# Sixteen-row units of one channel block, and early products along W, in a spectral filter of 16 images

**Profiler page.** The page is one execution under the profiler, slowest core; times in us unless marked ns, Lnnn a source line. Parts: engine busy times, 40 slices in busy tenths (PEclk is TensorE's granted clock), DMA queues, the critical chain, the costliest instruction groups (busy, mean ns, idle before and its releaser), DMA issues.

```text
span 1383.9 us, 32120 instructions
## 1 busy us (share of the span) xinstructions
PE 1180.1 (85%) x13876; PEld 777.1 (56%) x13876; DVE 923.2 (67%) x1525; ACT 316.4 (23%) x833; POOL 0.2 (0%) x4
## 2 busy tenths in 40 slices
PE   7888888988898888888888898888888888889865
PEld 3564655655565564655656565554654646556553
DVE  0476685667758576685667757577585776766677
ACT  2221312222131221322222132221322213232210
POOL 0000000000000000000000000000000000000000
PEclk9999999999999999999999999999999999999998
DMA  9969999999999999999999999999999999999949
GB/s 360 395 231 415 399 410 412 392 415 394 416 409 401 411 394 413 397 410 408 390 406 393 416 399 389 398 381 414 408 390 395 391 414 406 403 412 396 414 176 363
DMA packets 148699, 540.94 MB, mean 391 GB/s; under 512 B 16848, under 2 KB 17232, under 8 KB 148432
## 3 DMA queue, kind: packets, MB, share of 16 engines
q1 hardware_dynamic: 148560, 538.89, 97.9%
HBM read 270.39 MB, written 268.44 MB: 389 GB/s over the span
## 4 chain that ended last, share of the span: by engine, by line
PE 47%; DMA 25%; DVE 20%; ACT 4%; issue 3%; SPq 1%; DVEq 0%
PE ps L482 14%; DMA x_slots<-in_x 12%; DMA out<-x_slots 12%; DVE x_slots L720 9%; PE ps L421 7%; PE ps L463 5%; PE ps L583 5%; PE ps L534 4%; PE ps L445 3%; PE ps L439 3%; PE ps L543 2%; ACT image L651 2%; DVE spectrum L836 2%; PE ps L554 1%; PE ps L566 1%
## 5 line engine op out<-in xcount | busy, mean ns | idle before, releaser
L720 DVE TENSOR_TENSOR x_slots<-ps,x_slots 128x1024 f32<-128x1024 f32 x512 | 604.0, 1219 | 159.5 <-PE ps L482 159.5
L482 PE MATMUL ps<-room,w_out_sb 32*128 32x256 f32 x4096 | 296.8, 402 | 105.9 <-DVE x_slots L720 104.8
L421 PE MATMUL ps<-x_slots,w_in_sb 128*32 128x256 f32 x4096 | 288.9, 390 | 30.3 <-DMA x_slots<-in_x 28.8
L482 PEld LDWEIGHTS ps<-room,w_out_sb 32*128 32x128 f32 x4096 | 195.2, 185 | 193.5 <-issue 187.8
L612 ACT COPY projected<-ps 128x256 f32<-128x256 f32 x256 | 95.4, 372 | 423.3 <-PE ps L421 423.3
L421 PEld LDWEIGHTS ps<-x_slots,w_in_sb 128*32 128x32 f32 x4096 | 101.9, 109 | 141.1 <-DMA x_slots<-in_x 51.2
L445 PE MATMUL ps<-mats_sb 128*128 128x256 bf16 x1028 | 156.1, 279 | 4.3 <-DMA mats_sb<-in_mats 4.3
L463 PE MATMUL ps<-mats_sb,spectrum 128*128 128x128 f32 x1024 | 146.0, 286 | 4.6 <-DVE spectrum L836 4.6
L463 PEld LDWEIGHTS ps<-mats_sb,spectrum 128*128 128x128 f32 x1024 | 126.4, 194 | 32.3 <-issue 23.2
L713 DVE TENSOR_TENSOR image<-image,ps 128x128 f32<-128x128 f32 x128 | 50.5, 395 | 131.5 <-PE ps L439 131.4
L439 PE MATMUL ps<-mats_sb,projected 128*128 128x128 f32 x512 | 112.9, 303 | 20.1 <-ACT projected L612 17.6
(11 more groups left out here) (54 smaller groups left out, 547.2 us busy)
## 6 DMA issues: line engine op xcount, KB each, us to landing
x_slots<-in_x SPq DMA_DIRECT2D x512, 512.0 KB, 10.1
out<-x_slots SPq DMA_DIRECT2D x512, 512.0 KB, 9.6
bin_counts_sb<-in_bin_counts SPq DMA_DIRECT2D x1, 1150.5 KB, 16.8
mats_sb<-in_mats SPq DMA_DIRECT2D x1, 482.0 KB, 3.6
w_out_sb<-in_w_out_t SPq DMA_DIRECT2D x8, 16.0 KB, 10.1
theta_sb<-in_theta SPq DMA_DIRECT2D x1, 65.0 KB, 9.0
reach_sb<-in_reach SPq DMA_DIRECT2D x1, 65.0 KB, 11.0
w_in_sb<-in_w_in_t SPq DMA_DIRECT2D x1, 16.0 KB, 3.3
```

The source lines that it names most:

```text
L421: mm = nc.tensor.matmul(pj[BAND * j:BAND * j + BAND, :], w_in_sb[:, k, :], xs[:, b.slot(t), k, 2 * W * rows:2 * W * rows + 2 * W], start=( ...
L482: mm = nc.tensor.matmul(expanded[n % 3][:, bank, columns], w_out_sb[rows, e, P * k:P * k + P], y_sb[block % 4][rows, :], start=True, stop= ...
L720: nc.vector.tensor_tensor(rows, expanded[n % 3], rows, ALU.add).then_inc(added, 1)
```

**Timings so far.**

- median of 3 runs: 1384.73 us (1384.61 to 1389.16)
- profiled execution: 1385.72 us, span 1383.9 us
- TensorE busy: 1180.1 us, 85% of the span
- VectorE busy: 923.2 us, 67%
- ScalarE busy: 316.4 us, 23%
- DMA: 540.94 MB, mean 391 GB/s; 148,699 packets, 148,432 of them under 8 KB
- tile loads: 512 of 512 KB, median 10.1 us from issue to landing
- tile stores: 512 of 512 KB, median 9.6 us
- chain that ended last: PE 47%, DMA 25%, DVE 20%, ACT 4%, issue 3%

**Task.**

```python
x_proj = jnp.einsum('mc,bchw->bmhw', w_in, x)
fs = jnp.fft.fftshift(jnp.fft.fft2(x_proj, norm='ortho'), axes=(-2, -1))
mag_avg = jnp.abs(fs).mean(axis=1)
weighted = (mag_avg * high_mask).reshape(B, -1)
energy = jax.vmap(lambda w: jax.ops.segment_sum(w, bin_idx, num_segments=N_BINS))(weighted)
...
gain = jnp.where(enh > 0, jnp.float32(ALPHA), jnp.float32(1.0))
gain = gain * (1.0 - other_high) + other_high * BETA
fs_enh = fs * gain[:, None, :, :]
x_enh = jnp.fft.ifft2(jnp.fft.ifftshift(fs_enh, axes=(-2, -1)), norm='ortho').real
out = jnp.einsum('cm,bmhw->bchw', w_out, x_enh)
return x + out
```

**Change tried.** The slot holds 16 rows of one channel block instead of 8 rows of both, so that a row of a transfer has 8 KB and a transfer 1 MB. The last two units of an image are still loaded in tile halves of 512 KB (`load_late`), and the first two of an image are stored in halves. Stores and loads are spaced anew; the last stores of an image are followed by loads of the next image's units, two of them behind the third store. The next image has 2 tiles ahead of the product back along H instead of 3, with 8 more idle products there, and the expansions are spread over the tiles in another way.

The products along W of the rows that are complete once tile 11 is folded with tile 4 (tiles 4 to 11) are issued after the projections of tiles 13 and 14 (`transform_early`); those for tiles 0 to 3 and 12 to 15 follow after tile 15. Each product covers 32 rows instead of 64, and the four of a round go to four column strips. They lie in PSUM three modes to a bank, so six copies by bank replace four by group of modes, and half of the groups use a table with its bands swapped.

The diff, cut:

```diff
@@ -32,10 +32,10 @@
 BANDS = P // BAND
 PARTS = 3
-AHEAD = 3
+AHEAD = 2
 WARM_BEFORE = {8: 16}
-EXPANDS = [(s,) for s in range(9)] + [(9, 10), (11, 12), (13, 14), (15,), (), (), (), ()]
+EXPANDS = [(s,) for s in range(8)] + [(8, 9), (10, 11), (12, 13), (14, 15), (), (), (), (), ()]
 PAIRS = 2 * TILES
 BLOCKS = 8
 BLOCK_TILES = TILES // BLOCKS
...
@@ -55,12 +55,29 @@
 ORDER = [(t + i, k) for t in range(0, TILES, 2) for k in range(NK) for i in range(2)]
 ADDED = {pair: n + 1 for n, pair in enumerate(ORDER)}
-FIRST_STORES = 4
-STORES_PER_TILE = 3
-NEEDED = max(ADDED[t, k] for t in range(TILES - SPARE) for k in range(NK))
-LATE_HALVES = [(t, k) for t in range(SPARE, TILES) for k in range(NK)]
-SPARE_HALVES = [(t, k) for t in range(SPARE) for k in range(NK)]
-STORES_BETWEEN = 3
+UNITS = TILES
+FIRST_STORES = 2
+NEEDED = UNITS - SPARE
+STORES_BETWEEN = 2
+def unit_of(t, k):
+    return NK * (t // 2) + k
+def store_parts(unit):
+    return 2 if unit < 2 else 1
+BANK_MODES = 3
+HALF_BANKS = -(-M // BANK_MODES)
+ROUNDS = M // 2
+EARLY_ROUNDS = {TILES - 3: range(0, 4), TILES - 2: range(4, ROUNDS)}
+ROUNDS_FOR_BANK = [3, 4, 5, 8, 8, 8]
+BANKS_FOR_GROUP = [2, 4, 6, 6]
 HIGH_RATIO, ALPHA, BETA = 0.3, 1.2, 0.8
...
@@ -182,8 +202,8 @@
     onehot_len = sum((end - first) * (hi - lo) for first, end, lo, hi in tiers)
-    x_tiles = x.rearrange("b (k p) (t r) w -> b t p k (r w)", k=NK, r=ROWS)
-    out_tiles = out.rearrange("b (k p) (t r) w -> b t p k (r w)", k=NK, r=ROWS)
+    x_units = x.rearrange("b (k p) (u r) w -> b u k p (r w)", k=NK, r=2 * ROWS)
+    out_units = out.rearrange("b (k p) (u r) w -> b u k p (r w)", k=NK, r=2 * ROWS)
     with ExitStack() as ctx:
         def sb(name, shape, dt=F32):
...
@@ -192,7 +212,8 @@
         def sem(name):
             return ctx.enter_context(nc.semaphore(name))
-        xs = sb("x_slots", [P, SLOTS, NK, ROWS * W])
+        xs = sb("x_slots", [P, SLOTS, 2 * ROWS * W])
+        part_of = lambda t: slice(ROWS * W * (t % 2), ROWS * W * (t % 2) + ROWS * W)
         mats_sb = sb("mats_sb", [P, mats.shape[1]])
         w_in_sb = sb("w_in_sb", [P, NK, BAND])
         w_out_sb = sb("w_out_sb", [P, 2, C])
...
@@ -260,7 +281,7 @@
-        half = [ps[:, 2 * g:2 * g + 2, 0:GW] for g in range(GROUPS)]
+        half = [ps[:, m // BANK_MODES, 2 * HW_ * (m % BANK_MODES):2 * HW_ * (m % BANK_MODES) + 2 * HW_] for m in range(M)]
         back_h = [ps[:, g, :].rearrange("p (m n) -> p m n", m=MG) for g in range(GROUPS)]
         spec = [ps[:, 2 * g:2 * g + 2, 0:GW].rearrange("p c (m k) -> p c m k", m=MG) for g in range(GROUPS)]
         mag_sums = ps[:, 0, 0:HW_]
...
@@ -311,15 +333,17 @@
             def at(self, per_batch, n):
                 return per_batch * self.number + n
-            def slot(self, t):
-                return (TILES * self.number + t) % SLOTS
-            def loads(self, t):
-                return (TILES * self.number + t) // SLOTS + 1
-            def freed(self, t):
-                uses = (TILES * self.number + t) // SLOTS
-                return 16 * uses
+            def slot(self, unit):
+                return (UNITS * self.number + unit) % SLOTS
+            def loads(self, unit):
+                use = UNITS * self.number + unit
+                return sum(u % UNITS < UNITS - NK for u in range(use % SLOTS, use + 1, SLOTS))
+            def freed(self, unit):
+                use = UNITS * self.number + unit
+                return sum(16 * store_parts(u % UNITS) for u in range(use % SLOTS, use, SLOTS))
             def before(self):
                 return Batch(self.number - 1)
...
@@ -340,64 +364,79 @@
             sp.wait_ge(cleared, 1)
             sp.dma_start(w_in_sb[:, :, 0:M], w_in_t.rearrange("(k p) m -> p k m", k=NK)).then_inc(w_in_loaded, 16)
-            def load(b, t, k):
-                slot = b.slot(t)
-                if b.freed(t) > 0:
-                    sp.wait_ge(slot_free[slot][k], b.freed(t))
-                sp.dma_start(xs[:, slot, k], x_tiles[b.number, t][:, k]).then_inc(x_loaded[slot][k], 16)
-            def store(b, n):
-                t, k = ORDER[n]
-                slot = b.slot(t)
-                sp.wait_ge(added, b.at(PAIRS, n + 1))
-                sp.dma_start(out_tiles[b.number, t][:, k], xs[:, slot, k]).then_inc(slot_free[slot][k], 16)
+            def load(b, unit):
+                slot = b.slot(unit)
+                if b.freed(unit) > 0:
+                    sp.wait_ge(slot_free[slot], b.freed(unit))
+                sp.dma_start(xs[:, slot], x_units[b.number, unit // NK, unit % NK]).then_inc(x_loaded[slot], 16)
+            def load_late(b):
+                for t in (TILES - 2, TILES - 1):
+                    for k in range(NK):
+                        slot = b.slot(unit_of(t, k))
+                        if b.freed(unit_of(t, k)) > 0:
+                            sp.wait_ge(slot_free[slot], b.freed(unit_of(t, k)))
+                        sp.dma_start(xs[:, slot, part_of(t)],
+                                     x_units[b.number, t // 2, k][:, part_of(t)]).then_inc(late_loaded[t % 2][k], 16)
+            def store(b, unit):
+                slot = b.slot(unit)
+                t, k = NK * (unit // NK), unit % NK
+                if store_parts(unit) == 2:
+                    for half_tile in (t, t + 1):
+                        sp.wait_ge(added, b.at(PAIRS, ADDED[half_tile, k]))
+                        sp.dma_start(out_units[b.number, unit // NK, k][:, part_of(half_tile)],
+                                     xs[:, slot, part_of(half_tile)]).then_inc(slot_free[slot], 16)
+                else:
+                    sp.wait_ge(added, b.at(PAIRS, ADDED[t + 1, k]))
+                    sp.dma_start(out_units[b.number, unit // NK, k], xs[:, slot]).then_inc(slot_free[slot], 16)
             def step(b):
                 if b.number == 0:
-                    for t in range(TILES):
-                        for k in range(NK):
-                            load(b, t, k)
-                        if t == BANDS:
+                    for unit in range(UNITS - NK):
+                        load(b, unit)
+                        if unit == BANDS:
                             sp.wait_ge(cleared, 2)
                             for n in range(2 * BANDS):
                                 sp.dma_start(w_out_sb[M * n:M * n + M, n % 2, :], w_out_t).then_inc(tables_in, 16)
                             sp.dma_start(theta_sb[:], theta).then_inc(tables_in, 16)
                             sp.dma_start(reach_sb[:], reach).then_inc(tables_in, 16)
+                    load_late(b)
                     sp.dma_start(counts_sb[:], bin_counts).then_inc(tables_in, 16)
-                    for t, k in SPARE_HALVES:
-                        load(b.after(), t, k)
+                    for unit in range(SPARE):
+                        load(b.after(), unit)
                     return
                 issued = 0
-                for i, (t, k) in enumerate(LATE_HALVES):
-                    due = min(FIRST_STORES + STORES_PER_TILE * i // NK, NEEDED)
+                for unit in range(SPARE, UNITS - NK):
+                    due = min(FIRST_STORES + 3 * (unit - SPARE) // 2, NEEDED)
                     for n in range(issued, due):
                         store(b.before(), n)
                     issued = due
-                    load(b, t, k)
+                    load(b, unit)
+                assert issued == NEEDED
+                load_late(b)
                 spare = 0
-                for n in range(issued, PAIRS):
-                    store(b.before(), n)
-                    if b.number + 1 < B:
-                        t, k = SPARE_HALVES[spare]
-                        if n >= ADDED[TILES - SPARE + t, k] - 1 + STORES_BETWEEN:
-                            load(b.after(), t, k)
-                            spare += 1
+                for unit in range(NEEDED, UNITS):
+                    store(b.before(), unit)
+                    if b.number + 1 < B and unit - NEEDED >= STORES_BETWEEN:
+                        for n in range(2 if spare == 0 else 1):
+                            load(b.after(), spare + n)
+                        spare += 2 if spare == 0 else 1
                 if b.number + 1 < B:
-                    for t, k in SPARE_HALVES[spare:]:
-                        load(b.after(), t, k)
+                    for unit in range(spare, SPARE):
+                        load(b.after(), unit)
             batches(step)
-            for n in range(PAIRS):
-                store(Batch(B - 1), n)
+            for unit in range(UNITS):
+                store(Batch(B - 1), unit)
             for slot in range(SLOTS):
-                total = len(range(slot, B * TILES, SLOTS))
-                for k in range(NK):
-                    sp.wait_ge(slot_free[slot][k], 16 * total)
+                total = sum(store_parts(u % UNITS) for u in range(slot, B * UNITS, SLOTS))
+                sp.wait_ge(slot_free[slot], 16 * total)
         @block.tensor
...
```

(69 more changed lines are left out.)

**Forecast.** The prediction took transfers, helped by a serial stage between images, to bound the kernel. 1384.7 - 19 (shorter chain) - 2 (8 KB packets) + 3 (coarser unit) gave about 1366 us, 8 times in 10 between 1343 and 1389.

**After the run.** New time over old: 1.0406, so slower.

| | before | changed |
|---|---|---|
| median | 1384.67 us (1384.33 to 1389.16, 4 runs) | 1442.1 us (1435.72 to 1445.59, 4 runs) |
| ratio | | 1.0406, 95% interval 1.0368 to 1.0443 |
| span of the profiled execution | 1383.9 us | 1433.9 us |
| mean DMA rate | 391 GB/s | 377 GB/s |
| granted TensorE clock, mean | 0.984 | 0.965 |

What follows compares the result with a forecast made beforehand.

Steps and rivals of the forecast that it cites:

- The chain from the last load to the first add: Between images, before the first store: earlier, split products along W and copies by bank save 1 to 1.5 us per image.
- the 19 forecast: Whole-run gain from the shorter wait before each image's first add: 16 times 1.2 us is 19 us.
- Packets of 8 KB bring 2 us: In the DMA transfers: larger packets may save overhead of their own, counted as 2 us.
- The coarser unit costs 3 us in all: Last store 1 MB behind the last add, 1.3 us once, and loads waiting for two adds and a whole store: 3 us.
- strongest way to the other side: At 670, coarser chain of store, free slot and load opens a 1.5 us larger hole per image; then 1390 us.

**Why the prediction was wrong.**

The main cause of the measured outcome is the size of what is waited for. The change makes a unit of 1 MB the thing that is stored, freed and loaded: it is stored after two adds, its place is loaded again only when the whole megabyte has landed, and nothing of the next megabyte is projected before all of it is there. With that taken back alone (each 512 KB with semaphores of its own, units, order, early products and 4 KB rows otherwise as in a run that took 1442.5 us) the kernel took 1382.1 us. Those 60 us more than make up the loss of 57 us against the kernel before. They are not all that the new transfers cost: the early products with the old transfers took 1374.0 us, so 8 to 12 us stay lost to the new slots and their queue order even with fine waits.

Point by point:

- **The chain from the last load to the first add gets 1 to 1.5 us shorter: right, a little small.** The products along W behind tile 15 went from 3.77 to 1.98 us, the chain from 29.7 to 27.9. The reordered products with the old transfers took 1374.0 us against 1386.3, 0.9897 (0.9858 to 0.9935). That is 12 to 14 us; the 19 forecast lie at the edge of the interval. The shorter chain counts in part only: 16 times 1.8 would be 29 us, but the period between first adds fell from 83.7 to 83.3 us, as the transfers bound the time between images. And this gain came with the old transfers only. With the coarse units it was gone, for the units alone gave 1.0346 and both together 1.0406 (1.0368 to 1.0443), where the product of the two ratios is 1.024; no run shows why.
- **Packets of 8 KB bring 2 us: right that they bring little, but read from the wrong rows.** The forecast took the windows from 50 to 53 us of the kernel before (399, 392, 411 GB/s) for those of a table with 9 KB rows. But that table's packets start between 46.7 and 52.1 us, 121 of the 128 before 50.4; the window from 48 to 49, in which they are four packets in five, has 433 GB/s. The good stretches of the trace rose from 418 to 426 GB/s. A packet of 8 KB has a median of 309 ns against 159 for 4 KB, 2.8% less per byte, but in the mean 333 against 168, 0.9% less. With rows of 4 KB and all else the same the kernel took 1442.5 us, with 8 KB 1442.1. The Trainium skill, Perfetto Trace Analysis, section DMA Optimizations, says that going from small transfers, its example starts at 2 KB, to 4 or 8 KB "can dramatically improve throughput". No run here has transfers of x at 2 KB. From 4 KB to 8 KB this case shows 2.8% in the median packet and no time at all.
- **The coarser unit costs 3 us in all: this is the step that failed.** The units alone, on the kernel before, took 1438.6 us, ratio 1.0346 (1.0279 to 1.0414), by which they cost about 48 us. The prediction counted 1.3 us for the last store and left 1.7 us, for the whole execution, for a load's wait for two adds and a whole store; but that wait comes back in every image. It did name the right mechanism as its strongest way to the other side, a new hole at the first adds, but priced it at 1.5 us per image. Measured, the period from first add to first add went from 83.7 to 88.0 us, 4.3 more, although the chain had got 1.8 us shorter. The size was there to be had from the trace: before, the first load into a freed slot goes out 4.0 us behind the first store, and DMA falls short by 2.2 us around it. A load that waits for a second add, and for twice the bytes to land, must come some microseconds later, in every image; it came 9.6 us behind.
- **A wait near an empty queue was not looked for elsewhere.** The seventh of the loads that fill the spare slots for the next image waited for the last store, with 1.0 MB left in the queue, and lost 2.1 us per image, and it also held back the first stores, as one queue issues all in order: the first add ended at 684.67 and its store went out at 686.3. With three stored units ahead, spare loads one store later, and the seventh spare load behind the next first store, the 1 MB units took 1416.6 us, so the order is worth 25 us while the waits are coarse. It is no cause by itself: with fine waits the same new order made 1382.1 us into 1418.7, because six spare loads do not last until the first add (111 GB/s at a DMA share of 0.27 in the 3 us there).
- **What comes behind it.** TensorE works in a fixed order, so a late x also delays the expansions behind it, and with them the adds, the stores and the next free slots. The changed kernel's matmuls waited 83 us for x instead of 29 and its weight loads 109 instead of 51. After one such wait (0.57 us busy in 3) the granted clock was 0.50 for 6 us, which is the lower of its two levels, 1.2 GHz instead of 2.4.

What stays open: the own semaphores undo three waits at once (of the store for two adds, of the load for 1 MB landed, of the projection for 1 MB). Which of the three costs most was not tried. Nor was a kernel with 8 KB rows and waits of 512 KB, which needs transfers of 64 partitions. Nor is it known what keeps the fine waits 8 to 12 us behind the early products with the old transfers.

**What to carry to other kernels.**

When slots are reused in a ring, and the next load waits for a store to land, the unit of the wait sets how long the queue must live on what is already in it. Doubling it cost 4.0 us in every period here (87.2 against 83.2 us between first adds, packets and order the same), while packets of twice the size gained nothing. Before making transfers larger, list for each load that waits how many megabytes stand behind the transfer that it waits for, and keep that above what drains meanwhile (here transfers that found over 3 MB in the queue lost 0.06 us, those that found 1 MB or less about 2). The Trainium skill, Perfetto Trace Analysis, section DMA Optimizations, says that splitting DMAs may let some start sooner, and may finish the whole sooner if the DMA engines are generally idle. Here splitting each 1 MB transfer in two gained nothing by itself (1442.5 us against 1442.1), though the engines were at a share of 0.97 to 0.99 rather than idle. With semaphores of its own for each part it gave back 60 us at that share, as the parts were stored, freed and loaded sooner.

**What was not expected of the hardware.**

A DMA engine can look busy while it moves little. In the changed kernel the stretch 688 to 691 has a share of 0.94 at 269 GB/s, against 1.02 at 426. The packets' durations show it: 309 ns in the median for 8 KB, but a mean of 333 and 905 at the 99th percentile. With more in the queue ahead of the waiting loads, at the same 8 KB, the mean was 318 and the 99th percentile 625. A short queue is not all of it. This stretch had 3 to 5 MB issued and not yet landed:

```profile
661.00:664.00 3.00, 2.96 (x17) 2.36 (x15) 2.61 (x8) 2.75 (x9) 0.00 (x0) 1.00 0.96 279
```

So the GB/s of a stretch tell what is lost, and its busy share does not. What holds these packets up inside the engine no run here shows.
